# Summing moved rows by fp32 one-hot products, two blocks per load and per compare

## What was changed

The split into bf16 parts is gone, and GpSimd has no work in this stage. The one-hots are fp32 and lie in the memory that held the remainders; a block is 5 fp32 products. A load, a comparison on VectorE and the activations on ScalarE serve two blocks (10 tiles, of which VectorE makes 7 and ScalarE 3) in 4 slots; the additions stay one for each block and run four blocks late, one ahead of the comparison and one behind it. The number of blocks is rounded up to 724.

```diff
--- before.py
+++ after.py
@@ -35,13 +35,14 @@
 NB = 25
 BT = TILES // NB
 ROW = D + 1
-NQ = (E + NW * (GE - 1)) // GE + 1
+NQ = ((E + NW * (GE - 1)) // GE + 2) // 2 * 2
+NP = NQ // 2
 QP = 6
 EPS = 1e-05
 UB = 7
 NU = NW // UB
 S = 4
-LAG = 3
+LAG = 4
 NCOL = 4
 C = 64
 KB = (N + C - 1) // C
@@ -887,8 +888,10 @@
 
 
 
-    SL = 8
-    VT = 3
+    SP = 4
+    SL = 2 * SP
+    VT = 7
+    R = 2 * G
     with ExitStack() as ctx:
         def sb(name, shape, dt):
             return ctx.enter_context(nc.sbuf_tensor(name, shape, dt))
@@ -897,103 +900,91 @@
             return ctx.enter_context(nc.semaphore(name))
 
 
-        rows = split3(tables[:, 0:2 * SL * G * ROW].bitcast(F32), SL)
-        left = split3(tables[:, 2 * SL * G * ROW:2 * SL * G * (ROW + D)].bitcast(F32), SL)
-        rest = sb("rows_rest", [P, SL, G * D], BF16)
-        hot = sb("lane_hot", [P, SL, G, P], BF16)
-        away = sb("lanes_away", [P, SL, G - VT, P], BF16)
+        rows = tables[:, 0:2 * SP * R * ROW].bitcast(F32).rearrange("p (a b c) -> p a b c", a=SP, b=R)
+        hot = tables[:, 2 * SP * R * ROW:2 * SP * R * (ROW + P)].bitcast(F32).rearrange("p (a b c) -> p a b c", a=SP, b=R)
+        away = sb("lanes_away", [P, SP, R - VT, P], BF16)
         ps = ctx.enter_context(nc.psum_tensor("ps_moved", [P, SL, 512], F32))
-        rows_in = [sem(f"moved_in{s}") for s in range(SL)]
-        left_made, hot_made, away_made, act_hot_made = sem("left_made"), sem("lane_hot_made"), sem("away_made"), sem("act_hot_made")
+        rows_in = [sem(f"moved_in{s}") for s in range(SP)]
+        hot_made, away_made, act_hot_made = sem("lane_hot_made"), sem("away_made"), sem("act_hot_made")
         summed, added, cleared = sem("rows_summed"), sem("sums_added"), sem("sums_cleared")
-        passed = sem("sum_moved_passed")
         block = ctx.enter_context(nc.Block())
-
-        def high_rows(s):
-            return split3(high_halves(rows[:, s, :]), G)[:, :, 0:D]
 
         @block.sync
         def _(sp):
-            def body(q, s, use, _):
-
-                wait(sp, summed, q - (SL - 1))
-                sp.dma_start(rows[:, s, :], moved[bass.ds(q * GE, GE), :].rearrange("(p r) c -> p (r c)", p=P)).then_inc(rows_in[s], 16)
-            over_groups(sp, NQ, body, slots=SL)
-
-        @block.gpsimd
-        def _(pool):
-            def body(q, s, use, _):
-
-                wait_alone(pool, rows_in[s], use * 16 + 16, passed)
-                pool.tensor_tensor(split3(left[:, s, :], G), split3(rows[:, s, :], G)[:, :, 0:D], high_rows(s), ALU.subtract).then_inc(left_made, 1)
-            over_groups(pool, NQ, body, slots=SL)
+            def body(p, s, use, _):
+
+                wait(sp, summed, p * 2 - 2 * (SP - 1))
+                sp.dma_start(rows[:, s, :, :].rearrange("p (a r) c -> p a (r c)", a=2),
+                             moved[bass.ds(p * (2 * GE), 2 * GE), :].rearrange("(a p r) c -> p a (r c)", a=2, p=P)).then_inc(rows_in[s], 16)
+            over_groups(sp, NP, body, slots=SP)
 
         @block.scalar
         def _(act):
             def near(s):
                 act.activation(hot[:, s, VT:, :], away[:, s, :, :], ACT.Relu, bias=ones[:, 0:1], scale=-1.0).then_inc(act_hot_made, 1)
 
-            def body(q, s, use, _):
+            def body(p, s, use, _):
                 act.wait_ge(rows_in[s], use * 16 + 16)
 
-                wait(act, act_hot_made, q - (SL - 1))
-                for j in range(VT, G):
-                    last = act.activation(away[:, s, j - VT, :], lane_row[:, :], ACT.Abs,
-                                          bias=rows[:, s, j * ROW + D:j * ROW + D + 1], scale=-1.0)
+                wait(act, act_hot_made, p - (SP - 1))
+                for j in range(VT, R):
+                    last = act.activation(away[:, s, j - VT, :], lane_row[:, :], ACT.Abs, bias=rows[:, s, j, D:ROW], scale=-1.0)
                 last.then_inc(away_made, 1)
-                if not is_first(q):
-                    act.wait_ge(away_made, q)
-                    near((s - 1) % SL)
-            over_groups(act, NQ, body, slots=SL)
-            act.wait_ge(away_made, NQ)
-            near((NQ - 1) % SL)
+                if not is_first(p):
+                    act.wait_ge(away_made, p)
+                    near((s - 1) % SP)
+            over_groups(act, NP, body, slots=SP)
+            act.wait_ge(away_made, NP)
+            near((NP - 1) % SP)
 
         @block.vector
         def _(dve):
             regs = [dve.alloc_register(f"sum_dve{i}") for i in range(SL + LAG)]
 
-            def load(q0, count):
-
-                dve.load(regs[0:count + LAG], q_tab[0:1, bass.ds(q0, count + LAG)])
-                return [dve.snap(x).with_bounds(min_val=0, max_val=NW - 1) for x in regs[0:count + LAG]]
-
-            def add(q, s, win):
+            def load(p0, count):
+
+                dve.load(regs[0:2 * count + LAG], q_tab[0:1, bass.ds(p0 * 2, 2 * count + LAG)])
+                return [dve.snap(x).with_bounds(min_val=0, max_val=NW - 1) for x in regs[0:2 * count + LAG]]
+
+            def add(q, bank, win):
                 dve.wait_ge(summed, q + 1)
 
                 wait(dve, added, q)
                 here = cols(acc, win * D, D)
-                dve.tensor_tensor(here, here, ps[:, s, 0:D], ALU.add).then_inc(added, 1)
+                dve.tensor_tensor(here, here, ps[:, bank, 0:D], ALU.add).then_inc(added, 1)
 
             dve.memset(acc, 0.0).then_inc(cleared, 1)
             dve.wait_ge(cleared, 1)
 
-            def body(q, s, use, wins):
+            def body(p, s, use, wins):
+                late = not (isinstance(p, int) and p < 2)
+                bank = (2 * s - LAG) % SL
+                if late:
+                    add(p * 2 - LAG, bank, wins[2 * s])
 
                 dve.wait_ge(rows_in[s], use * 16 + 16)
                 dve.tensor_tensor(hot[:, s, 0:VT, :], lane_row[:, :].unsqueeze(1).to_broadcast([P, VT, P]),
-                                  split3(rows[:, s, :], G)[:, 0:VT, D:D + 1].to_broadcast([P, VT, P]), ALU.is_equal)
-                dve.wait_ge(left_made, q + 1)
-                dve.tensor_tensor(rest[:, s, :], left[:, s, :], high_halves(left[:, s, :]), ALU.subtract).then_inc(hot_made, 1)
-                if not (isinstance(q, int) and q < LAG):
-                    add(q - LAG, (s - LAG) % SL, wins[s])
-            over_groups(dve, NQ, body, load, slots=SL)
-            wins = load(NQ - LAG, LAG)
+                                  rows[:, s, 0:VT, D:ROW].to_broadcast([P, VT, P]), ALU.is_equal).then_inc(hot_made, 1)
+                if late:
+                    add(p * 2 - LAG + 1, bank + 1, wins[2 * s + 1])
+            over_groups(dve, NP, body, load, slots=SP)
+            wins = load(NP - 2, 2)
             for i in range(LAG):
                 add(NQ - LAG + i, (NQ - LAG + i) % SL, wins[LAG + i])
 
         @block.tensor
         def _(pe):
-            def body(q, s, use, _):
-                pe.wait_ge(hot_made, q + 1)
-                pe.wait_ge(act_hot_made, q + 1)
-
-                wait(pe, added, q - (SL - 1))
-                for j in range(G):
-                    parts = high_rows(s)[:, j, :], high_halves(left[:, s, :])[:, j * D:(j + 1) * D], rest[:, s, j * D:(j + 1) * D]
-                    for i, part in enumerate(parts):
-                        last = pe.matmul(ps[:, s, 0:D], hot[:, s, j, :], part, start=(i == j == 0), stop=(i == 2 and j == G - 1))
-                last.then_inc(summed, 1)
-            over_groups(pe, NQ, body, slots=SL)
+            def body(p, s, use, _):
+                pe.wait_ge(hot_made, p + 1)
+                for a in range(2):
+
+                    wait(pe, added, p * 2 + a - (SL - 1))
+                    for j in range(G):
+                        if a * G + j == VT:
+                            pe.wait_ge(act_hot_made, p + 1)
+                        last = pe.matmul(ps[:, 2 * s + a, 0:D], hot[:, s, a * G + j, :], rows[:, s, a * G + j, 0:D], start=j == 0, stop=j == G - 1)
+                    last.then_inc(summed, 1)
+            over_groups(pe, NP, body, slots=SP)
 
 
 def nodes(nc, ident, eps, weight, xs, dinv, acc, W_T, b_b, W1_T, b1_b, tables, a_dram, b_dram, x1_dram, x1T_dram):
```

## What the kernel has to compute

```python
row = jnp.concatenate([edge_index[0], loop])          # src, then the self loops
col = jnp.concatenate([edge_index[1], loop])          # dst
norm_w = dinv[row] * w * dinv[col]
agg = jax.ops.segment_sum(norm_w[:, None] * x[col], row, num_segments=N)
return agg @ W.T + b
# layer 1: messages from x[src], x[dst] and edge_attr, summed at dst, then a GRU
```

## Baseline

| What | Value |
|---|---|
| Median of three runs | 13,610.93 us (13,599.08 to 13,611.99) |
| The profiled execution's own time, and its span | 13,607.45 us, 13,605.6 us |
| First and last addition of this stage, start | 6,543.3 us, 7,619.5 us (723 additions) |
| Busy in the span | TensorE 7,641.9, VectorE 6,080.4, ScalarE 2,256.8, GpSimd 7,584.4 us |
| Granted TensorE clock, whole span | 0.555 of 2.4 GHz |
| Granted clock from 1,300 to 1,400 us (another stage) | 1.00, TensorE busy 73.75 us |
| DMA, mean over the span | 70 GB/s |

### One profiled run, no edit

How to read it: one execution, slowest core, us unless ns; L and a number is a source line. 1 busy time by engine, 2 the same in 40 slices (tenths; PEclk the granted TensorE clock), 3 DMA queues, 4 the chain that set the end, 5 groups by cost and what they waited for, 6 DMA issues and landing times. The chain is left out here.

```text
span 13605.6 us, 232069 instructions
## 1 busy us (share of the span) xinstructions
PE 7641.9 (56%) x59805; PEld 6007.7 (44%) x59806; DVE 6080.4 (45%) x18225; ACT 2256.8 (17%) x7946; POOL 7584.4 (56%) x7653
## 2 busy tenths in 40 slices
PE   5777323222333333333566667777777777777779
PEld 4666311111111111111455456666666666666665
DVE  6999633333333333333799743333333333333333
ACT  0000011111111111111677300000000000000001
POOL 3666366666666666666555235555555555555552
PEclk9999655555555555555555555555555555555555
DMA  6300122222222222221344322222222222222221
GB/s 274 126 0 0 35 65 63 63 63 63 63 63 64 63 63 62 64 63 62 100 111 112 86 69 64 64 64 64 65 64 64 63 65 65 64 63 64 64 65 36
DMA packets 627618, 950.46 MB, mean 70 GB/s; under 512 B 202831, under 2 KB 381213, under 8 KB 627329
## 3 DMA queue, kind: packets, MB, share of 16 engines
q1 hardware_dynamic: 427582, 640.84, 15.8%
q0 software_dynamic: 200000, 309.20, 8.2%
HBM read 690.33 MB, written 259.09 MB: 70 GB/s over the span
## 5 line engine op out<-in xcount | busy, mean ns | idle before, releaser
L1251 POOL DMA_INDIRECT tables<-a_half,src_i x3125 | 2980.1, 954 | 2712.5 <-ACT src_i L1342 1846.8
L853 POOL DMA_INDIRECT moved<-tables,place x3125 | 3110.5, 995 | 1941.9 <-issue 891.5
L815 PE MATMUL ps_rows<-tables,dst_hot 128*128 x10830 | 869.1, 239 | 3196.7 <-issue 2181.6
L815 PEld LDWEIGHTS ps_rows<-tables,dst_hot 128*128 128x128 bf16 x10830 | 685.9, 125 | 3641.2 <-issue 3597.0
L1372 PE MATMUL ps_msum<-tables,src_cols 128*128 128x64 f32 x6250 | 1608.0, 409 | 987.8 <-issue 985.3
L1372 PEld LDWEIGHTS ps_msum<-tables,src_cols 128*128 128x128 f32 x6250 | 1458.4, 322 | 1180.1 <-issue 1174.9
L773 DVE CUSTOM_DVE_ANT_0 junk<-ps_place,place_hot 128x98 f32<-128x98 f32 x3125 | 608.7, 254 | 2135.8 <-remote 1834.5
L843 ACT ACTIVATE tables<-ps_rows,edge_cols 128x64 f32<-128x64 f32 x3125 | 704.0, 330 | 4292.1 <-remote 3675.8
L1353 ACT ACTIVATE src_cols<-src_cols 128x640 f32<-128x640 f32 x625 | 460.3, 736 | 4874.6 <-DVE src_cols L1276 4118.1
L1399 PE MATMUL ps_pre<-b_rows,tables 64*128 64x128 bf16 x9375 | 1112.7, 309 | 14.7 <-issue 13.2
L564 POOL TENSOR_TENSOR tables<-hi_hot,edge_cols 128x490 f32<-128x490 bf16 x625 | 853.5, 1366 | 472.4 <-DVE hi_hot L573 471.6
(11 more groups left out here) (229 smaller groups left out, 9854.2 us busy)
## 6 DMA issues: line engine op xcount, KB each, us to landing
dst_rows<-in_dst SPq DMA_DIRECT2D x625, 320.0 KB
tables<-moved SPq DMA_DIRECT2D x723, 162.5 KB, 2.2
moved<-sums SPq DMA_DIRECT2D x180, 650.0 KB, 9.0
m_dst_rows<-in_dst SPq DMA_DIRECT2D x625, 160.0 KB
moved<-tables,place POOLq DMA_INDIRECT x3125
tables<-a_half,src_i POOLq DMA_INDIRECT x3125
b_rows<-b_half SPq DMA_DIRECT2D x625, 48.0 KB
base_rows<-tile_bases SPq DMA_DIRECT2D x625, 2.9 KB
```

The costliest lines, as they stand in the source:

```text
L815: last = pe.matmul(ps_rows[:, h, j * D:(j + 1) * D], dst_hot[:, slot, j * P:(j + 1) * P], cols(parts, win * (3 * D) + i * D, D), start=beg ...
L853: pool.indirect_dma_start(out=moved[:, :], out_offset=bass.IndirectOffsetOnAxis(ap=place[:, s, j:j + 1], axis=0), in_=rows[:, s, j, :], in ...
L1251: pool.indirect_dma_start(out=a_rows[:, s, j, :], out_offset=None, in_=a_dram[:, :], in_offset=bass.IndirectOffsetOnAxis(ap=src_i[:, s, j: ...
```

## On the chip

Change in run time: +3.8%.

The kernel takes 14,121.65 us (median of 8 runs, 14,116.49 to 14,144.84) against 13,603.29 us (8 runs) before. The ratio is 1.0382, with a 95% interval of 1.0371 to 1.0393: it is 518 us slower. The profiled execution took 14,114.17 us, with a span of 14,112.0 us.

The account below looks back on a forecast made before the run. TensorE was taken to bound the summing stage: 724 blocks at 2.33 us are 1,687 us against 1,076, +611 us, plus about 15 us for loop turns; 13,611 + 626 = 14,237 us, range 14,180 to 14,300 us.

Parts of the forecast that it names:

- VectorE sets the pace before, and loses the split: Summing stage: VectorE, busy 94.67 of 100 us, sets the pace; without the split it needs 1.18 us a block, 0.31 less.
- TensorE becomes the bound and nothing else reaches it: Summing stage: TensorE bounds at 2.33 us a block; compare, loads and additions are no longer than that.
- Five fp32 products cost 2.33 us: Summing stage: a block's five fp32 products take 2.33 us, read in the message stage; 724 blocks take 1,687 us, +611.
- 15 us for loop turns: Summing stage: about 15 us added for loop turns, which no longer hide in TensorE's idle time.
- Nothing outside the stage was expected to change: Rest of the kernel: the forecast added no term there; its 626 us all came from the summing stage.
- A rise of the clock to 2.4 GHz as the way to a faster kernel: Summing stage: at 2.4 GHz five products cost 1.17 us, stage about 860 us, kernel 13,395 us; chance of faster 0.09.

## Review

### Why the prediction was right in direction and wrong in size

The kernel was forecast at 14,237 us, 626 us slower than before, and measured 14,121.65 us, 518 us slower. The main cause of the 518 us is that five fp32 products cost TensorE more than fifteen bf16 products, and more than the 1.488 us a block that VectorE had needed. In the changed kernel TensorE is busy 100.00 of 100 us in the summing stage, with one fp32 record in 213 ns, ten records and 2.13 us a block. The stage went from 1,076.7 to 1,544.3 us. With the fp32 products alone put into the kernel before, without any pairing, the stage took 1,542.3 us. With the pairing alone, and the bf16 products as before, it took 1,010.5 us.

*VectorE sets the pace before, and loses the split: right.* VectorE went from 94.67 to 33.59 us busy in 100 us. The forecast allowed it 1.18 us a block as an upper bound, and it needs 0.76 at the most.

*TensorE becomes the bound and nothing else reaches it: right.* It waited for other engines once, 33.9 us ahead of the first product, and not again in the stage.

*Five fp32 products cost 2.33 us: this is the step that failed.* They cost 2.13 us. The 2.33 us were read in the message stage, a later stage that has such products, from the start of the first of ten records to the first product of the next line. So they held, beside ten records, some 0.2 us until that other product began. The weight loads there in the kernel before show it, in an earlier burst of eight and in this one (timeline, start us, us):

```profile
8506.52 1.78 PEld L1372 LDWEIGHTS ps_msum<-tables,src_cols 128*128 128x128 f32 x8 [0.65 <-issue]
...
8512.05 2.21 PEld L1372 LDWEIGHTS ps_msum<-tables,src_cols 128*128 128x128 f32 x10 [0.22 <-issue]
8514.37 0.34 PEld L1393 LDWEIGHTS ps_pre<-c_parts,attr_rows 9*128 9x128 bf16 x4
```

Eight loads end within 1.78 us and ten within 2.21 us, so two more cost 0.43 us, about 215 ns each. In the summing stage nothing comes between the bursts, and 724 blocks take 1,544 us where 1,687 had been forecast: 143 us too much.

*15 us for loop turns: not there.* The term came from no row. TensorE shows no idle time at the turns, and 7,240 records in 1,544.3 us are 213 ns each with the turns counted in.

*Nothing outside the stage was expected to change: wrong by 43 us.* The message stage went from 5,364.9 to 5,408.2 us with no change in its code. It is not the place of its data in DRAM (5,343.8 us when only that was shifted in the kernel before) and not the length of TensorE's program (5,402.4 us with 190 idle instructions put in). When ScalarE's and SyncE's programs in the changed kernel were brought back to their length by 26 and 19 instructions that do nothing, the message stage took 5,359.6 us and the kernel 14,066.68 us instead of 14,121.65. By what path is open.

The terms then add up: the forecast of 626 us, less 143, less 15, plus 43, less 4 for a stage that began 4.1 us earlier, is 507 us, against 506 us between the two spans and 518 us between the medians. That the forecast is off by no more than 115 us is in part luck: it overstated the summing stage by 158 us, and 43 us that it did not foresee made up for some of that.

*A rise of the clock to 2.4 GHz as the way to a faster kernel: rightly rated low, at 0.09.* It stayed at 0.50, 1.2 GHz, though TensorE was busy all the time.

Why a record costs 213 ns: with one-hots of 64 lanes instead of 128 as weights, and the moving columns left at 64, the records came 107 ns apart at the same clock. So the width of the weights sets the step, and not the rows that are moved. That it is their load, and not the writing of the output, which is as wide as the weights, fits weight loads that are busy 100.00 of 100 us, but was not tried apart. 213 ns are 256 cycles of 1.2 GHz, two for each of the 128 weight columns. The bf16 products of before step much faster over weights as wide; two rows of that kernel's timeline, four tiles of three products apart:

```profile
7000.04 0.24 PE L994 MATMUL ps_moved<-rows_rest,lane_hot 128*128 128x64 bf16 x1
...
7000.68 0.24 PE L994 MATMUL ps_moved<-rows_rest,lane_hot 128*128 128x64 bf16 x1
```

Twelve products in 0.64 us are 53 ns each, 64 cycles of 1.2 GHz, one for each moving column. Fifteen of them are 0.80 us, against 2.13 us for five in fp32. The Trainium skill, "TensorE: Matmul & The Clock Gate", section "Weight-path perf modes — Fast Weight Load (FWL) and DoubleRow", says that the fast weight load is used with 128 weights and not with fp32 types. The steps in the two traces agree with it, 53 ns a product with bf16 weights and 213 ns a record with fp32 weights of the same width; that the fast load was on in the first is not shown by itself.

### What to carry to other kernels

Before products are joined into fewer fp32 ones, count the weight loads: here, with 64 moving columns, 128 weight columns and a clock of 1.2 GHz, one fp32 product costs two loads of 213 ns, and three bf16 products on the same weights cost 160 ns in all. A step length is read from the distance of records inside a burst, or from two bursts of different length, and not from the burst's start to the next line's start. And when a stage that nobody touched shifts by some tenths of a per cent, compare TensorE's "issue" idle time over the whole stage, and not of one line, and count the other engines' programs among the suspects: idle instructions put into them are a cheap trial.

### What the runs showed of the hardware

With TensorE and its weight loads busy 100.00 of 100 us the granted clock stayed at 0.50 for the whole stage of 1,544 us. With half the weight columns TensorE was as busy at first, at twice as many records in a us, and the clock rose from 0.50 to 1.00 between 6,543 and 6,545 us, with the first product at 6,539.0. It stayed at 1.00 to the end of the stage, at 79.55 us busy in 100. So the busy time that the profile shows did not tell the clock here.

With 64 fp32 weight columns the records came 61 ns apart at 1.00, against 107 ns at 0.50: nearly half, and not quite.

VectorE's comparison of 384 elements took 831 ns on average with a bf16 result while GpSimd worked on the split, and 552 ns with an fp32 result while GpSimd had nothing to do; for 896 elements it was 1,647 ns and 1,085 ns. The type is not what made the difference. In the kernel before, a comparison with a bf16 result is as fast when no instruction of GpSimd runs beside it; two comparisons, and the instructions of GpSimd around them:

```profile
7009.35 0.94 DVE L973 TENSOR_TENSOR lane_hot<-lane_row,tables 128x384 bf16<-128x384 bf16 x1
...
7010.75 0.55 DVE L973 TENSOR_TENSOR lane_hot<-lane_row,tables 128x384 bf16<-128x384 bf16 x1
```

```profile
7009.09 0.79 POOL L928 TENSOR_TENSOR tables<-tables 128x320 f32<-128x320 f32 x1 [0.60 <-DMA tables<-moved]
...
7011.49 0.78 POOL L928 TENSOR_TENSOR tables<-tables 128x320 f32<-128x320 f32 x1 [1.61 <-DMA tables<-moved]
```

Of 669 comparisons from 6,560 to 7,560 us, 95 have no instruction of GpSimd beside them, and 94 of these take 0.54 to 0.56 us; of the 477 that share more than 0.45 us with one, 470 take over 0.6 us. So the split cost VectorE more than its own subtraction: GpSimd's part of it slowed the comparisons too, by 0.39 us where the two ran together.

45 instructions more in ScalarE's and SyncE's programs, which do nothing, shortened a later stage by 48.6 us. What went was idle time of TensorE, which fell from 1,506.1 to 1,454.3 us.
